# Attention and expert tail on one core: the first group's norm, the first expert's matmuls and the last norm are reordered

### What does this kernel compute?

```python
qkv = x @ in_proj_w.T + in_proj_b
scores = jnp.einsum('tbhd,sbhd->bhts', q, k) * scale
attn = jax.nn.softmax(scores, axis=-1)
ctx = jnp.einsum('bhts,sbhd->tbhd', attn, v).reshape(T, B, C)
attn_out = ctx @ out_w.T + out_b
h = _layernorm(x + attn_out, ln1_g, ln1_b)
logits = flat @ router_w.T + router_b
_, top_i = jax.lax.top_k(softmax(logits), 2)
assign = jnp.max(top_i, axis=-1)
for e in range(E):                      # 8 experts
    he = gelu(flat @ w1[e].T + b1[e], approximate=False)
    oe = he @ w2[e].T + b2[e]
    out = jnp.where((assign == e)[:, None], oe, out)
return _layernorm(h + moe_out, ln2_g, ln2_b)   # + x2, the residual
```

### What was edited?

VectorE's program does the norm of group 0 (attention_out(0)) ahead of the first half of softmax 1, and the second half of softmax 1 after the routing of group 0. TensorE's program issues the three matmuls of expert 0 of group 0 ahead of the one-hot transposes. The norm of the last group leaves the shared path: VectorE applies it to all four tiles in two operations per tile, (z - mean) * gain and then * dev + residual; ScalarE's half falls away. Its output goes out in two DMAs of two tiles.

```diff
-            normal_z(GROUPS - 1)                       # ScalarE
...
+            def moments(src):                          # statistics, cut out of row_norm
...
+                return base, mean, var
...
             def finish_last():
                 g = GROUPS - 1
+                dve.wait_ge(z_done, GROUPS)
+                dve.wait_ge(dev2_done, 2 * g)
+                base, mean, var = moments(z_of(g))
+                dev, mu = dev2[:, g * GT:(g + 1) * GT], off2[:, g * GT:(g + 1) * GT]
+                vec.tensor_copy(mu, mean).then_inc(last_mean, 1)
+                r = rsqrt_half(stepper(stat_step, base), var, LN_EPS)
+                vec.tensor_copy(dev, r).then_inc(dev2_done, 2)
+                z3 = z_of(g).rearrange("p (b c) -> p b c", c=P)
+                dve.wait_ge(last_mean, 1)
+                for t in range(GT):
+                    vec.scalar_tensor_tensor(out=z3[:, t], in0=z3[:, t], scalar=mu[:, t:t + 1],
+                                             in1=row_bc[:, R_G2:R_G2 + P], op0=ALU.subtract,
+                                             op1=ALU.mult).then_inc(last_step, 1)
+                dve.wait_ge(dev2_done, 2 * GROUPS)
                 dve.wait_ge(base_done, GROUPS)
-                z3 = z_of(g).rearrange("p (b c) -> p b c", c=P)
-                dve.wait_ge(normal2_dve, GT // 2 * GROUPS)
-                dve.wait_ge(normal2_done, GT // 2 * GROUPS)
                 for t in range(GT):
-                    vec.tensor_tensor(z3[:, t], z3[:, t], row_bc[:, R_G2:R_G2 + P], ALU.mult).then_inc(last_step, 1)
-                    if t >= 1:
-                        dve.wait_ge(last_step, t)
-                        vec.tensor_tensor(z3[:, t - 1], z3[:, t - 1], x2_part(g)[:, t - 1], ALU.add).then_inc(last_done, 1)
-                dve.wait_ge(last_step, GT)
-                vec.tensor_tensor(z3[:, GT - 1], z3[:, GT - 1], x2_part(g)[:, GT - 1], ALU.add).then_inc(last_done, 1)
+                    dve.wait_ge(last_step, t + 1)
+                    vec.scalar_tensor_tensor(out=z3[:, t], in0=z3[:, t], scalar=dev[:, t:t + 1],
+                                             in1=x2_part(g)[:, t], op0=ALU.mult, op1=ALU.add).then_inc(last_done, 1)
...
             scores(0, ("q", LAST, B))
+            attention_out(0)
             s1 = softmax(1)
-            attention_out(0)
-            softmax_norm(1, *s1)
             h_low_part(0)
             route(0)
+            softmax_norm(1, *s1)
             values(1)
...
-            second_norm(3)
             finish_last()
...
             router(0)
+            pe.wait_ge(w1_lo_done, 1)                  # TensorE
+            expert_in(0, 0)
             turn_onehot(0)
-            pe.wait_ge(w1_lo_done, 1)
             for g in range(GROUPS):
-                if g == 0 or not ahead(g - 1):
+                if g and not ahead(g - 1):
                     expert_in(g, 0)
```

More of the change, by code:

```diff
@@ L259, in build @@
         x2_kept, w1_hi_done, w1_lo_done = sem("x2_kept"), sem("w1_hi_done"), sem("w1_lo_done")
-        turned_prod = sem("turned_prod")
+        turned_prod, last_mean = sem("turned_prod"), sem("last_mean")
         ld_kq, early_step, early_done = sem("ld_kq"), sem("early_step"), sem("early_done")
@@ L461, in _ @@
                 j, b0 = g // 2, GT * (g % 2)
[L462 to L469, removed]
+                parts = 1 if g + 1 < GROUPS else 2
+                n = GT // parts
+                for k in range(parts):
+                    if g + 1 < GROUPS:
+                        sp.wait_ge(fin_done, g + 1)
+                    else:
+                        sp.wait_ge(last_done, n * (k + 1))
+                    at = (g % 2) * GC + k * n * P
+                    sp.dma_start(out[b0 + k * n:b0 + (k + 1) * n, j * P:(j + 1) * P, :].rearrange("b p c -> p b c"),
+                                 zf[:, at:at + n * P].rearrange("p (b c) -> p b c", c=P)).then_inc(out_sent[g % 2], 16)
             for i in range(2):
-                sp.wait_ge(out_sent[i], 16 * GROUPS // 2)
+                sp.wait_ge(out_sent[i], 16 * (GROUPS // 2 + i))
         @block.gpsimd
@@ L1236, in rsqrt_half @@
                 return g_now
-            def row_norm(src, dev, off, done, before, normal):
+            def moments(src):
                 base = norm_steps[0]
@@ L1252, in row_norm @@
                 mean, var = (aggr.rearrange("p (t k) -> p t k", k=2)[:, :, k] for k in range(2))
+                return base, mean, var
+            def row_norm(src, dev, off, done, before, normal):
+                base, mean, var = moments(src)
                 r = rsqrt_half(stepper(stat_step, base), var, LN_EPS)
```

### Where does the old version spend its time?

How to read it: one execution, slowest core, us unless ns; L and a number is a source line. 1 busy time by engine, 2 the same in 40 slices (tenths; PEclk the granted TensorE clock), 3 DMA queues, 4 the chain that set the end, 5 groups by cost and what they waited for, 6 DMA issues and landing times.

```text
span 626.9 us, 10807 instructions
## 1 busy us (share of the span) xinstructions
PE 542.6 (87%) x3774; PEld 484.9 (77%) x3774; DVE 505.4 (81%) x939; ACT 284.7 (45%) x526; POOL 269.8 (43%) x237
## 2 busy tenths in 40 slices
PE   5787999999999999999999999989656437998993
PEld 5787988989998998999899889979533325666762
DVE  5999788697888878889887888988655999988475
ACT  6562536535553654455365345536212024453342
POOL 4555123031514314261543438172681656839222
PEclk9998999999999999999999999999965675999898
DMA  8830000100100110101012010102470000000001
GB/s 275 294 110 1 1 0 19 43 1 18 40 18 0 33 59 0 40 35 33 0 50 75 0 49 35 50 0 59 152 302 0 0 2 0 1 1 1 1 19 50
DMA packets 17574, 29.24 MB, mean 47 GB/s; under 512 B 1664, under 2 KB 12168, under 8 KB 17552
## 3 DMA queue, kind: packets, MB, share of 16 engines
q1 hardware_dynamic: 17552, 28.97, 13.5%
HBM read 23.33 MB, written 5.64 MB: 46 GB/s over the span
## 4 chain that ended last, share of the span: by engine, by line
PE 68%; DVE 23%; issue 4%; POOL 2%; ACT 2%; DMA 1%; SPq 0%; DVEq 0%; ACTq 0%
PE pg L295 6%; PE pu L295 6%; PE pu L297 5%; PE pu L296 5%; PE pg L297 5%; PE pg L296 5%; PE acc L295 4%; PE acc L296 4%; PE acc L297 4%; PE r L1453 4%; DVE h_lo L944 3%; DVE hidden L959 3%; PE r L1641 2%; PE r L1523 2%; PE r L1513 1%
## 5 line engine op out<-in xcount | busy, mean ns | idle before, releaser
L959 DVE SCALAR_TENSOR_TENSOR hidden<-hidden,coef,pu 128x512 f32<-128x512 f32 x144 | 106.1, 740 | 52.7 <-PE pu L297 33.6
L771 ACT ACTIVATE hidden<-pg 128x512 f32<-128x512 f32 x144 | 85.2, 597 | 116.3 <-PE pg L297 113.4
L944 DVE TENSOR_TENSOR h_lo<-hidden,h_hi 128x512 fp32r<-128x512 f32 x144 | 132.2, 920 | 1.4 <-DVE lnT L1005 0.2
L295 PE MATMUL pg<-x_hi,w_hi 128*128 (+1 forms) x288 | 90.4, 314 | 24.4 <-DVE w_lo L903 13.9
L492 POOL TENSOR_TENSOR state<-state,qT 128x512 f32<-128x512 f32 x31 | 43.1, 1391 | 143.0 <-DVE state L986 143.0
L707 ACT ACTIVATE h_hi<-hidden 128x512 fp32r<-128x512 f32 x130 | 81.5, 627 | 41.3 <-DVE hidden L959 41.3
L295 PE MATMUL acc<-h_hi,w_hi 128*128 128x256 f32 x288 | 85.2, 296 | 3.4 <-DVE h_lo L944 3.4
L295 PE MATMUL pu<-x_hi,w_hi 128*128 (+1 forms) x288 | 83.9, 291 | 0.1
L296 PE MATMUL pg<-x_lo,w_hi 128*128 (+1 forms) x288 | 82.4, 286 | 0.0
L297 PE MATMUL pg<-x_hi,w_lo 128*128 (+1 forms) x288 | 82.3, 286 | 0.0
L296 PE MATMUL pu<-x_lo,w_hi 128*128 (+1 forms) x288 | 82.2, 286 | 0.0
(11 more groups left out here) (217 smaller groups left out, 1193.3 us busy)
## 6 DMA issues: line engine op xcount, KB each, us to landing
w_raw<-experts SPq DMA_DIRECT2D x5, 768.0 KB, 6.3
qkvp_scratch<-stage SPq DMA_DIRECT2D x7, 512.0 KB, 2.6
att<-qkvp_scratch SPq DMA_DIRECT2D x2, 1792.0 KB, 12.0
w_raw_third<-experts SPq DMA_DIRECT2D x3, 768.0 KB, 6.2
kq<-qkvp_scratch SPq DMA_DIRECT2D x2, 768.0 KB, 5.0
kq<-qkvp_scratch SPq DMA_DIRECT2D x2, 640.0 KB, 4.3
x_sb<-xT SPq DMA_DIRECT2D x9, 128.0 KB, 2.6
kq<-qkvp_scratch SPq DMA_DIRECT2D x2, 512.0 KB, 3.9
```

The lines of the kernel that those rows point to most:

```text
L295: pe.matmul(dst, l_hi, m_hi, start=start, stop=False)
L771: nc.scalar.activation(hidden[:, s:s + 2 * T], pg[n % 2][:, :], ACT.Silu).then_inc(silu_done, 1)
L944: vec.tensor_tensor(h_lo[:, s:s + 2 * T], hidden[:, s:s + 2 * T], h_hi[:, s:s + 2 * T].bitcast(F32), ALU.subtract).then_inc(lo_done, 1)
L959: vec.scalar_tensor_tensor(out=hidden[:, s:s + 2 * T], in0=hidden[:, s:s + 2 * T], scalar=coef[:, bass.ds(b * NE + n // 2, 1)], in1=pu[n % ...
```

### What were the times without the change?

| what | value |
|---|---|
| time, median of 3 runs | 629.39 us (628.28 to 629.91) |
| profiled execution | 628.67 us, span 626.9 us |
| mean granted TensorE clock | 0.938 |
| TensorE (PE) busy | 542.6 us, 87% |
| VectorE (DVE) busy | 505.4 us, 81% |
| ScalarE (ACT) busy | 284.7 us, 45% |
| GpSimd (POOL) busy | 269.8 us, 43% |
| chain that ended last | PE 68%, DVE 23%, issue 4%, POOL 2%, ACT 2% |

### What happened to the run time?

About level: a run takes 0.39% more time than it did.

The changed kernel takes 632.63 us (median of 22 executions), the kernel before in the same session 630.12 us (22). The ratio is 1.0039, with a 95% interval of 1.0025 to 1.0052: slower by about 2.5 us. Single executions of either kernel spread over more than 5 us (627.6 to 632.99 before, 629.12 to 635.51 after), so a difference of this size is read from medians and from the trace, not from two single times.

A forecast was written before the change was run, and what follows sets the result against it. The prediction took the tail to be bound by one chain passed among VectorE, TensorE, ScalarE and GpSimd, each in program order. Terms +3.8 - 0.4 - 1.0 = +2.4 us on 629.4 gave 631.8 us, range 629.0 to 634.3.

The forecast's parts named there:

- +3.8 - 0.4 = +3.4 us for the late values: Group 1: +3.8 us through projection, norm and routing after GpSimd's late values, less 0.4 us from less contention.
- ScalarE's half of the first norm starts about where it did, because its exponential 1 stands ahead of it: Group 0: ScalarE's unchanged program runs exponential 1 first, so its half of the norm still starts about 513.6 us.
- The one-hot comes about 1 us sooner: Group 0: moving the 2.4 us normalisation of softmax 1 brings the one-hot about 1 us ahead of 521.92.
- GpSimd starts 7 us later and ends 5 to 7 us later: Group 1's two value tiles: start near 523.5 us instead of 516.52, end at 533 to 535 instead of 528.0.
- the 9.5 us of an undisturbed GpSimd: Group 1's two value tiles: at best about 9.5 us on an undisturbed port, instead of 11.5 us.
- TensorE's transposes wait 2.5 to 4.5 us: Group 1: TensorE's transposes, at 530.61 us before, wait 2.5 to 4.5 us for GpSimd's value tiles.
- +3.8 us at the norm of group 1: Group 1: projection, norm and routing follow the late transposes serially, costing +3.8 us there.
- 0.4 us won back from less contention: Credit against the group 1 delay: less contention wins back 0.4 us.
- The end saves 1.0 us: Program end, dev to last addition, 3.1 us before: about 2 us remain; less the added copy, 1.0 us is saved.
- The first expert's matmuls ahead of the one-hot transposes save 0.5 to 1 us at that place: Group 0: the first expert's three matmuls leave the path at the one-hot, some 0.5 to 1 us more.
- The strongest way to the other side: GpSimd and VectorE finish group 1's values by 531; earlier one-hot and shorter end give 627.2 us; chance of faster 0.11.

### Why was the prediction right?

The forecast was 631.8 us against 629.4, 2.4 us slower; measured were 632.63 against 630.12, 2.5 us slower (ratio 1.0039, interval 1.0025 to 1.0052). The main cause is the one it named. The second half of softmax 1 also releases GpSimd's two value tiles of group 1, and the change puts it behind the routing of group 0. GpSimd starts them 6.7 us later, and TensorE, in program order, stands idle for 6.0 us ahead of their transposes. With this half of the softmax alone put back ahead of the routing, and all else as changed, the kernel takes 627.88 us (ratio 0.9954, interval 0.9932 to 0.9976). With this half alone moved late in the kernel before, it takes 635.72 us (1.0092, interval 1.0059 to 1.0124). The same line costs 4.75 us in the one setting and 5.6 us in the other, which the intervals do not tell apart.

The line put back also shows what the total hides: the rest of the change gains 2.3 us, 1.1 of it at the end. The other 1.2 us or so, from the first norm and the first expert's matmuls moved ahead, had no term of its own in the forecast, whose +3.8 - 0.4 = +3.4 us for the late values were counted against the kernel before; by the medians they compare with about 4.8 - 1.2 = 3.6 us. That the profiles add up to the same total is partly luck: TensorE's clock took 1.1 us in one place and gave 1.5 back in another, and the forecast priced neither.

Step by step:

- "ScalarE's half of the first norm starts about where it did, because its exponential 1 stands ahead of it": right. It starts 10.0 us behind the last product of scores, 10.15 before, since ScalarE's program was not reordered. So the first norm ahead of softmax 1 gains only 0.15 us at this place. With the normalisation put back and the norm still first, the one-hot comes 0.5 us sooner than in the kernel before and the transposes of group 1 0.76 us.
- "The one-hot comes about 1 us sooner": 1.29 us. Most of it is not the norm but the low part of h on VectorE (hT_lo, 128x512), which took 2.40 us beside a GpSimd instruction and takes 0.69 us now that GpSimd has nothing to do yet. With the normalisation alone moved late in the kernel before, hT_lo takes 0.69 us too, and the one-hot comes 1.04 us sooner without the norm being moved. The gain and the loss have the same source.
- "GpSimd starts 7 us later and ends 5 to 7 us later": 6.7 and 7.1 us. Both tiles together took 11.8 us, 11.5 before; the 9.5 us of an undisturbed GpSimd did not come, as they still ran beside VectorE's values. The first product took 3.01 us and the second 1.96. The estimate itself was fair: GpSimd's next tile, with nothing beside it, took 4.7 us (538.30 to 542.97).
- "TensorE's transposes wait 2.5 to 4.5 us": 4.57 us, just above the upper end.
- "+3.8 us at the norm of group 1": mis-sized. It was 5.7 us, namely the 4.6 us of the wait and 1.1 us of lower clock behind it: 0.62 granted where it was 0.81 before. The forecast had named the lower clock without giving it a price.
- "0.4 us won back from less contention": 0.5 us. It is the norm of group 1, whose two tiles on VectorE took 2.67 us instead of 3.22; GpSimd, further on with its work, ran instructions of 1.3 us beside them instead of a product of 2.0. In the profiles another 1.5 us came back that the forecast did not have, in the stretch between the norms of groups 2 and 3: the kernel before ran for some 3.5 us at the lower clock level there, the changed kernel at the upper one throughout. In the other four profiles, among them that with TensorE's order alone put back, the stretch had the lower level too, so nothing shows this to be a lasting gain of the change. In this pair of profiles it is what brings the sum near the forecast: 5.7 - 0.5 - 1.5 = 3.6 us (from unrounded figures) against 3.8 - 0.4 = 3.4.
- "The end saves 1.0 us": 1.1 us, of which 0.7 us are VectorE's two operations per tile without ScalarE and 0.4 us the smaller last DMA. With the new end alone the kernel took 629.88 us, ratio 0.9984, whose interval (0.9963 to 1.0005) does not exclude that nothing is gained; the trace of that kernel shows the same 1.1 us.
- "The first expert's matmuls ahead of the one-hot transposes save 0.5 to 1 us at that place": 0.5 us at the mask, and nothing at the transposes behind it. With TensorE's order alone put back, the transposes of group 1 start within 0.02 us of the same place, and the kernel takes 633.20 us against 632.63, a difference within the noise.

The strongest way to the other side, that GpSimd and VectorE finish the values of group 1 in time, did not come. It is, however, what the kernel does as soon as the one line is put back (627.88 us).

On the shorter hT_lo, the Trainium skill, "SBUF — State Buffer", section "SBUF: two separate sides", says of the port pair that VectorE and GpSimd share that it is "an **exclusive lock**, not a bandwidth split", taken for a whole instruction also by a VectorE operation with two inputs in SBUF while GpSimd reads SBUF. The traces agree: GpSimd's product began at 516.52 and took 1.96 us, VectorE's hT_lo began at 516.63 and ended at 519.03, that is 0.55 us behind the other's end, close to the 0.69 us that it takes alone. In the changed kernel VectorE's product of values came first, at 525.72 for 1.23 us, and GpSimd's, begun at 525.76, took 3.01 us instead of 1.96.

### What carries over to other kernels?

An instruction that is moved out of one engine's way is to be followed to every engine that waits for it: here 2.4 us of VectorE's work left the path of the routing, which became 1.3 us shorter, and the engine that it releases started 6.7 us later and made TensorE wait 4.6 us. A reordering has to be done on all engines that take part in the chain; the norm moved on VectorE alone and still met ScalarE's exponential (ScalarE's program reordered as well was not run). A change made of several reorderings is to be taken apart: this one loses 2.5 us, and with one line of it put back it gains 2.3. Where two executions are compared, count from the last common instruction ahead of the change: of the 5.0 us between the two profiles, 2.5 us lay before it.

### What did the runs show of the hardware?

TensorE's clock differed from one profiled execution to the next by more than some parts of this change are worth, in stretches with the same 133 matmuls that the change does not touch. From the norm of group 2 to that of group 3, where the changed kernel had 1.00 for 24.2 us, the kernel with the normalisation of softmax 1 put back had this:

```profile
560.10:586.00 25.90, 24.27 (x133) 17.64 (x133) 17.85 (x40) 9.26 (x15) 21.32 (x18) 0.87 0.00 1
```

and the kernel with the new end alone this:

```profile
561.50:588.70 27.20, 24.66 (x133) 18.18 (x132) 17.80 (x41) 9.26 (x15) 21.25 (x18) 0.87 0.00 1
```

The columns are start and end, us, busy time and instructions of PE, PEld, DVE, ACT and POOL, the granted clock, DMA share and GB/s.

What the lower level costs depended on where it fell. With TensorE's order put back the same stretch took 24.3 us at 0.93, as long as at 1.00, while the kernel before took 25.8 us at 0.93. The transposes of group 3, which wait for VectorE's values, show the difference, in the kernel before, in the changed kernel and with TensorE's order put back:

```profile
579.90 1.04 PE L1573 MATMUL pg<-ident,atn 128*128 128x128 f32 x4 [1.92 <-DVE atn L1116]
...
587.55 0.66 PE L1586 MATMUL pg<-ident,atn 128*128 128x128 f32 x4 [1.91 <-DVE atn L1118]
...
585.91 0.66 PE L1586 MATMUL pg<-ident,atn 128*128 128x128 f32 x4 [0.42 <-DVE atn L1118]
```

In the kernel before the clock was at its lower level behind the wait of 1.92 us, and the transposes took 1.04 us instead of 0.66. With TensorE's order put back it was at the lower level ahead of them, and the longer matmuls only made the wait shorter, 0.42 us.

In that kernel the stretch from the norm of group 3 to the last expert sum ran at 0.90, where the changed kernel had 1.00 and 31.9 us:

```profile
589.60:624.60 35.00, 34.36 (x188) 24.38 (x187) 23.36 (x106) 14.39 (x25) 8.13 (x7) 0.90 0.05 16
```

Counted from VectorE's last product of scores ahead of the reordered part, it came to the norm of group 3 1.2 us sooner than the changed kernel (84.08 and 85.29) and to the last expert sum 1.84 us later (119.03 and 117.19). What decides when the clock falls there was not tried.
